# Latent bias additions moved from VectorE to ScalarE, and the attention's value operand narrowed from 64 to 33 columns per head

## The chip, the cores and the metric

The kernel runs on the 8 cores of one Trainium2 chip. Every core does the same program on one of 8 sequences; the cores exchange nothing. The metric is the device time of the slowest core, in microseconds.

## The reference

One layer of a transformer with latent attention, 16 heads of 64, latent width 32, sequence length 2048, model width 1024:

```python
xn = layernorm(x)                                   # [8, 2048, 1024], one [2048, 1024] per core
q, k, v = heads(xn @ c_attn_w.T + c_attn_b)         # 16 heads of 64
q_lat = q @ q2l_w.T + q2l_b                         # 32 wide
k_lat, v_lat = k @ kv2l_w.T + kv2l_b, v @ kv2l_w.T + kv2l_b
q_lat = q_lat * cos + rotate_half(q_lat) * sin      # k_lat in the same way
att = softmax(causal((q_lat @ wqk_w.T + wqk_b) @ k_lat.T * 32**-0.5))
y = (att @ v_lat) @ l2o_w.T + l2o_b
s = y @ cproj_w.T + cproj_b
ffn = (silu(xn @ wg.T / 127) * (xn @ wu.T / 127)) @ wd.T / 127
out = x + s * silu(ffn)
```

## The kernel before

Each instruction is appended by a helper `E(engine, ...)` to its engine's list, with the resources it reads and writes; the waits follow from these, and every engine works its list strictly in the order in which the program was written. All transfers are issued by SyncE, in one order. The stages on a core:

1. **Layer norm** (lines 437 to 484): 16 tiles of 128 rows. A tile is loaded into a staging buffer (one of three: `wf0`, `wf1` and `xstage3`, which covers `wpb0` and `wpb1`), summed on VectorE (L450), squared on ScalarE (L452), scaled on VectorE (L470), transposed on TensorE (L474) and copied to `xnT` by ScalarE (L480).
2. **Attention**, by 8 groups of two heads (A and B). For group g: `emit_qkv_prep(g)`, then the attention proper of the group before, `emit_pass3(g-1)`, then `emit_prep_b(g)`. The last group's `emit_pass3(7)` stands alone at the end.
   - `emit_qkv_prep`: weights loaded (L516) and cast on VectorE (L518), 96 matmuls (L525) for q, k and v, evacuated with a bias by VectorE (L534). Then, for each of 4 chunks of 512 tokens, three latent projections (L556, L560, L564); the bias of q (L568) and of k (L580) is added, PSUM to SBUF in float32, into `latq` and `latk` (two buffers each, by the parity of the chunk); two multiplications with the cosine and sine tables and an addition follow for q (L571, L574, L577) and for k (L583, L586, L589), all on VectorE. The bias of v is added on ScalarE (L592).
   - `emit_prep_b`: the 32x32 product on q (L618, evacuated by ScalarE, L632), the transposes of v (L625), and 8 copies on VectorE (L641 for head A, L643 for head B) into `aug_v`. There each of 16 key blocks has 128 columns: 32 of head A, a column of ones, 31 of zeros, and the same for head B.
   - `emit_pass3`: for each of 4 query blocks j and each key block i up to the diagonal: the scores of both heads (L671, L677, 32 rows of the array each), two exponentials on ScalarE (L682, L685), on the diagonal two masks on VectorE (L689, L692), and, two key blocks later, the products with the values (L697 for head A into PSUM bank `PG`, L703 for head B into `PD`), whose row 32 is the softmax's denominator. At the end of a query block VectorE copies out denominators and values (L724 to L745); the next block's first stretch holds their logarithm and exponential on ScalarE (L729, L733), and an epilogue (L752 to L771) follows.
3. **Output projection** (L809), **gate and up** (L866) and **down projection** with the final product and sum (L929 to L947).

Of the kernel before, what the change touches and what calls it, by code (L numbers as in the profile page):

```python
# [8 lines left out]
F32 = mybir.dt.float32  # L9
BF16 = mybir.dt.bfloat16  # L10
I32 = mybir.dt.int32
AF = mybir.ActivationFunctionType
ALU = mybir.AluOpType
# [10 lines left out]
NCT = C // 128  # L24
# [203 lines left out]
def build_nc(taps=(), upto="p5", ngroups=NG, p1stage="full", gmode="full"):  # L228
# [21 lines left out]
    tapout("qkvt", [128, 3 * T], BF16)  # L250
    tapout("aug_q", [64, T], BF16)
    tapout("aug_k", [64, T], BF16)
    tapout("aug_v", [128, 16 * 128], BF16)
    tapout("ylr", [64, 512], BF16)
    tapout("latq0", [128, 512], F32)
    tapout("latk0", [128, 512], F32)
# [17 lines left out]
    with es:  # L274
        sb = {}
        def alloc(name, shape, dt):
            t = es.enter_context(nc.sbuf_tensor(name, shape, dt))
            sb[name] = t
            return t
# [21 lines left out]

        wbuf_b = alloc("wbuf_b", [128, 2048], BF16)

        ones64_b = alloc("ones64_b", [128, 256], BF16)
        rtmp0 = alloc("rtmp0", [128, 512], F32)
        rtmp1 = alloc("rtmp1", [128, 512], F32)
        xn_bufs = [rtmp0[:].bitcast(BF16), rtmp1[:].bitcast(BF16)]
# [12 lines left out]
        qkvt = [{k: carve(T) for k in "qkv"} for _ in range(2)]  # L320
        aug_q = [carve(T) for _ in range(2)]
        aug_k = [carve(T) for _ in range(2)]
        aug_v = [carve(16 * 128) for _ in range(2)]
        latq = [carve(1024).bitcast(F32) for _ in range(2)]
        latk = [carve(1024).bitcast(F32) for _ in range(2)]
        rvb = [carve(512) for _ in range(4)]
# [5 lines left out]
        rsc = carve(2048).bitcast(F32)  # L332
        rsrow = rsc[0:1, :]
        rlrow = rsc[32:33, :]
        hilo = rsc[64:65, :].bitcast(BF16)
        rb_f = carve(1024).bitcast(F32)
        ytmp_f = carve(1024).bitcast(F32)
        wf0 = carve(2048).bitcast(F32)
        wf1 = carve(2048).bitcast(F32)
        wpb01 = carve(2048)  # L340
        wpb0 = wpb01[:, 0:1024]
        wpb1 = wpb01[:, 1024:2048]
        xstage3 = wpb01.bitcast(F32)
        yT = arena2[:, 0:NG * T]
        gate_b = arena2[:, 0:T]
        up_b = arena2[:, T:2 * T]
# [38 lines left out]
        E = em.emit  # L385
# [32 lines left out]
        for pp in range(2):  # L418
            rav0 = res("aug_v%d" % pp)
            E("vector", lambda e, pp=pp: e.memset(aug_v[pp], 0.0),  # L420
              writes=[rav0], inc="dv")
            for col in (32, 96):
                ap = aug_v[pp].rearrange("p (k m) -> p k m", k=16)[:, :, col:col + 1]
                E("vector", lambda e, ap=ap: e.memset(ap, 1.0),
                  writes=[rav0], inc="dv")
# [1 line left out]
        rxnT = res("xnT")  # L427
        epscol = st_f[:, 159:160]
        E("vector", lambda e: e.memset(epscol, EPS), writes=[res("eps")], inc="dv")
        p0ev = []  # L430
        E("vector", lambda e: e.memset(ones64_b[64:65, 0:256], 0.0),
          writes=[res("ones64")], inc="dv")
        E("vector", lambda e: e.memset(ones64_b[64:65, 0:64], 1.0),
          writes=[res("ones64")], inc="dv")
        E("vector", lambda e: e.memset(ones64_b[64:65, 192:256], 1.0),
          writes=[res("ones64")], inc="dv")
        for tt in range(NT):
            bi = tt % 3
            wfp = (wf0, wf1, xstage3)[bi]
            rwf = res(("wf0", "wf1", "wpbx")[bi])  # L440
            xn_b = xn_bufs[tt % 2]
            jk_b = xn_b
            rxn = res("xn_b%d" % (tt % 2))
            st = st_f[:, tt * 8:tt * 8 + 8]
            rst = res("st%d" % tt)
            E("sync", lambda e, d=wfp, s=dram["x"][tt * 128:(tt + 1) * 128, :]:
              e.dma_start(out=d, in_=s), writes=[rwf], inc="dL", amt=16)
            if p0ev:
                p0ev.pop(0)()
            E("vector", lambda e, s=wfp, st=st: e.reduce_sum(st[:, 0:1], s, axis=AX.X),  # L450
              reads=[rwf], writes=[rst], inc="dv")
            E("scalar", lambda e, s=wfp, st=st, jk_b=jk_b: e.activation(  # L452
                jk_b, s, AF.Square, accum_out=st[:, 1:2]),
              reads=[rwf], writes=[rxn, rst], inc="sc")
            E("vector", lambda e, st=st: e.tensor_scalar(
                st[:, 2:3], st[:, 0:1], st[:, 0:1], 1.0 / (C * C), ALU.mult, ALU.mult),
              reads=[rst], writes=[rst], inc="dv")
            E("vector", lambda e, st=st: e.tensor_scalar(
                st[:, 3:4], st[:, 1:2], 1.0 / C, st[:, 2:3], ALU.mult, ALU.subtract),
              reads=[rst], writes=[rst], inc="dv")  # L460
            E("scalar", lambda e, st=st: e.activation(st[:, 4:5], st[:, 3:4], AF.Ln,
                                                      bias=epscol),
              reads=[rst, res("eps")], writes=[rst], inc="sc")
            E("scalar", lambda e, st=st: e.activation(st[:, 5:6], st[:, 4:5], AF.Exp,
                                                      scale=-0.5),
              reads=[rst], writes=[rst], inc="sc")
            E("vector", lambda e, st=st: e.tensor_scalar(
                st[:, 6:7], st[:, 0:1], st[:, 5:6], 1.0 / C, ALU.mult, ALU.mult),
              reads=[rst], writes=[rst], inc="dv")
            E("vector", lambda e, s=wfp, st=st, xn_b=xn_b: e.tensor_scalar(  # L470
                xn_b[:], s, st[:, 5:6], st[:, 6:7], ALU.mult, ALU.subtract),
              reads=[rwf, rst], writes=[rxn], inc="dv")
            for ct in range(NCT):
                E("tensor", lambda e, ct=ct, xn_b=xn_b: e.transpose(  # L474
                    PT[:, ct * 128:(ct + 1) * 128], xn_b[:, ct * 128:(ct + 1) * 128],
                    ident_b[:]),
                  reads=[rxn, res("ident_b")], writes=[rPT], inc="pe")
            xr = xnT[:].rearrange("p (c t) -> p c t", c=NCT)[:, :, tt * 128:(tt + 1) * 128]
            def ev(xr=xr, tt=tt):
                E("scalar", lambda e, xr=xr: e.copy(xr, PT[:, 0:1024].rearrange(  # L480
                    "p (c t) -> p c t", c=NCT)),
                  reads=[rPT], writes=[rxnT, res("xnT%d" % (tt // 4))], inc="sc")
            p0ev.append(ev)
        while p0ev:
            p0ev.pop(0)()
        if "xnT" in dbg:
            E("gpsimd", lambda e: e.dma_start(out=dbg["xnT"], in_=xnT[:]),
              reads=[rxnT], inc="dG", amt=16)

        alias_seed(res("rtmp0"), res("xn_b0"))  # L490
        alias_seed(res("rtmp1"), res("xn_b1"))
        alias_seed(res("wpb0"), res("wpbx"))
        alias_seed(res("wpb1"), res("wpbx"))
        ryT = res("yT")
        pending = [None]
        pending_sc = []
# [1 line left out]
        def emit_qkv_prep(g):  # L498
# [46 lines left out]
            for ch in range(4):  # L545
# [19 lines left out]
                    VL[0:64, :], wlat_v_b[:], qkvt[p]["v"][:, sl], start=True,  # L565
                    stop=True, skip_group_check=True),
                  reads=[res("wlat_v_b"), rv], writes=[rVL], inc="pe")
                E("vector", lambda e, lq=lq, QL=QL: e.tensor_scalar(  # L568
                    lq[:, 0:512], QL[:], blat_f[:, 0:1], None, ALU.add),
                  reads=[rQL, res("blat")], writes=[rlq], inc="dv")  # L570
                E("vector", lambda e, sl=sl, lq=lq: e.tensor_mul(  # L571
                    rtmp0[0:64, :], lq[0:64, 0:512], cos_f[:, sl]),
                  reads=[rlq, res("cos")], writes=[rt0], inc="dv")
# [3 lines left out]
                E("vector", lambda e, rp_=rp_: e.tensor_add(  # L577
                    rp_[:, 0:512], rtmp0[0:64, :], rtmp1[0:64, :]),
                  reads=[rt0, rt1], writes=[rrp], inc="dv")
                E("vector", lambda e, lk=lk, KL=KL: e.tensor_scalar(  # L580
                    lk[:, 0:512], KL[:], blat_f[:, 1:2], None, ALU.add),
                  reads=[rKL, res("blat")], writes=[rlk], inc="dv")
                E("vector", lambda e, sl=sl, lk=lk: e.tensor_mul(  # L583
                    rtmp0[0:64, :], lk[0:64, 0:512], cos_f[:, sl]),
                  reads=[rlk, res("cos")], writes=[rt0], inc="dv")
# [24 lines left out]
        def emit_prep_b(g):  # L610
# [18 lines left out]
            for ch in range(4):  # L629
                sl = slice(ch * 512, (ch + 1) * 512)  # L630
                WB, rWB = wbank[ch]
                E("scalar", lambda e, sl=sl, p=p, WB=WB: e.activation(  # L632
                    aug_q[p][0:64, sl], WB[0:64, :], AF.Identity, bias=bwqk_f[:]),
                  reads=[rWB, res("bwqk")], writes=[raq], inc="sc")
                srcT = PT[:, ch * 256:ch * 256 + 256].rearrange(
                    "p (k m) -> p k m", k=4)
                dstA = aug_v[p].rearrange("p (k m) -> p k m", k=16)[
                    :, ch * 4:(ch + 1) * 4, 0:32]
                dstB = aug_v[p].rearrange("p (k m) -> p k m", k=16)[
                    :, ch * 4:(ch + 1) * 4, 64:96]  # L640
                E("vector", lambda e, d=dstA, s=srcT[:, :, 0:32]: e.tensor_copy(d, s),  # L641
                  reads=[rPT], writes=[rav], inc="dv")
                E("vector", lambda e, d=dstB, s=srcT[:, :, 32:64]: e.tensor_copy(d, s),  # L643
                  reads=[rPT], writes=[rav], inc="dv")
# [10 lines left out]
        def emit_pass3(g):  # L655
# [6 lines left out]
            for j in range(4):  # L662
                ni = 4 * j + 4
                avq = []
                for i in range(ni):
# [29 lines left out]
                    def em_av(i=i, j=j, qoff=qoff, N=N, ip=ip, p=p,  # L695
                              rpa=rpa, rpb=rpb):
                        E("tensor", lambda e: e.matmul(  # L697
                            PG[0:64, qoff - 512 * j:qoff - 512 * j + N],
                            aug_v[p][:, i * 128:i * 128 + 64], pt_A[ip][:, 0:N],
                            start=(i == 0), stop=(i == 4 * j + 3),  # L700
                            skip_group_check=True),
                          reads=[rav, rpa], writes=[rPG], inc="pe")
                        E("tensor", lambda e: e.matmul(  # L703
                            PD[0:64, qoff - 512 * j:qoff - 512 * j + N],
                            aug_v[p][:, i * 128 + 64:(i + 1) * 128], pt_B[ip][:, 0:N],
                            start=(i == 0), stop=(i == 4 * j + 3),
                            skip_group_check=True),
                          reads=[rav, rpb], writes=[rPD], inc="pe")
# [279 lines left out]
```

How the kernel before makes its waits and increments, by code:

```python
                def body(eng):  # L103
                    waited = {}
                    for fn, ws, inc, amt in evs:
                        need = {}
                        for (sn, val) in ws:
                            if owner[sn] == engname == "tensor":
                                continue
                            if waited.get(sn, 0) < val and need.get(sn, 0) < val:
                                need[sn] = val
                        for sn, val in need.items():
                            eng.wait_ge(sems[sn], val)
                            waited[sn] = val
                        ins = fn(eng)
                        if inc is not None:
                            ins.then_inc(sems[inc], amt)
# [838 lines left out]
        def _final_wait(e):  # L956
            ins = None
            for pn, cnt in em.queue_totals("dL"):
                if cnt:
                    ins = e.wait_ge(sems[pn], cnt)
            for pn, cnt in em.queue_totals("dG"):
                if cnt:
                    ins = e.wait_ge(sems[pn], cnt)
            return ins
```

## Time and profile before

| | |
|---|---|
| time, median of 3 runs | 1817.32 us (1816.19 to 1819.08) |
| the profiled execution | 1819.08 us, of which the slowest core's span is 1817.6 us |
| spans of the cores | 1781.7 to 1817.6 us |
| busy on the slowest core | TensorE 1419.2 us (78%), VectorE 649.0 us (36%), ScalarE 605.2 us (33%) |
| layer norm; attention; rest (slowest core) | to about 120 us; to about 1221 us; to the end |

A share of busy time is a mean over stages with different limits; what matters for an edit is which wait ends last in the stage in which it lies. The pages' line numbers are those of the kernel before; PE is TensorE, PEld its weight loads, DVE is VectorE, ACT is ScalarE.

### The profile page before, as it was taken

The numbers are of one execution on the slowest core, as the hardware profiler recorded it, in microseconds if no ns is written. First come the engines' busy times: TensorE is split into PE (matmuls) and PEld (weight loads), VectorE is DVE, ScalarE is ACT, GpSimd is POOL, SyncE is SP. The second block draws the span as 40 slices with busy tenths as digits, with TensorE's granted clock in tenths as the row PEclk, the third lists the DMA queues.
The fourth block names the chain that finished last, engine by engine and source line by source line (L and its number), as shares of the span: only waits on it lengthen the run. The fifth ranks groups of instructions, "written<-read, shape, count | busy, mean of one in ns | idle before, by whom it ended". The sixth has DMA issues, their size and how long they took to land.

```text
span 1817.6 us, 17862 instructions; the slowest of 8 cores (1781.7 to 1817.6 us)
## 1 busy us (share of the span) xinstructions
PE 1419.2 (78%) x5152; PEld 512.3 (28%) x5152; DVE 649.0 (36%) x1241; ACT 605.2 (33%) x1106; POOL 0.2 (0%) x4
## 2 busy tenths in 40 slices
PE   0135588588598598587588688879999999999998
PEld 0111222122122122222222222224444444434443
DVE  3436633632622633633632633321122222212222
ACT  2421154154144154154154155544333333311101
POOL 0000000000000000000000000000000000000000
PEclk9997855755755755755755855559999999998889
DMA  3211000000000000000000100002222222244443
GB/s 101 86 64 35 24 1 12 24 1 12 24 1 12 24 1 12 24 1 12 24 1 8 28 0 1 0 24 59 93 70 82 74 78 81 71 128 132 134 139 116
DMA packets 19072, 82.24 MB, mean 45 GB/s; under 512 B 2914, under 2 KB 3492, under 8 KB 15780
## 3 DMA queue, kind: packets, MB, share of 16 engines
q1 hardware_dynamic: 18980, 81.11, 14.4%
q8 instruction: 46, 0.75, 0.2%
q14 instruction: 46, 0.38, 0.1%
HBM read 72.72 MB, written 8.39 MB: 45 GB/s over the span
## 4 chain that ended last, share of the span: by engine, by line
PE 69%; DVE 19%; issue 7%; ACT 3%; DMA 1%; DVEq 1%; SPq 0%; ACTq 0%
PE SA L866 9%; PE PG L697 7%; PE PD L703 6%; PE SA L671 6%; PE PA L525 6%; PE SA L929 5%; PE PB L525 5%; PE PB L866 5%; PE PA L866 5%; PE SA L752 3%; PE SA L756 3%; PE PA L929 3%; PE PB L929 3%; PE PA L809 2%; PE PB L809 2%
## 5 line engine op out<-in xcount | busy, mean ns | idle before, releaser
L682 ACT ACTIVATE arena<-SA 128x512 bf16<-128x512 f32 (+1 forms) x320 | 170.4, 533 | 250.3 <-DVE arena L768 133.5
L697 PE MATMUL PG<-arena 128*64 128x512 bf16 (+1 forms) x320 | 181.0, 566 | 58.4 <-DVE arena L692 33.4
L671 PE MATMUL SA<-arena 32*128 32x512 bf16 (+1 forms) x320 | 169.7, 532 | 18.3 <-DVE arena L761 9.6
L703 PE MATMUL PD<-arena 128*64 128x512 bf16 (+1 forms) x320 | 177.2, 563 | 4.9 <-DVE arena L745 4.5
L866 PE MATMUL SA<-xnT,wbuf_b 128*128 128x512 bf16 x768 | 173.6, 379 | 0.0
L525 PE MATMUL PA<-xnT,arena 128*128 128x512 bf16 x384 | 104.1, 420 | 55.9 <-DVE arena L518 55.9
L689 DVE TENSOR_TENSOR arena<-arena,mask_b 128x128 bf16<-128x128 bf16 x128 | 28.5, 223 | 288.3 <-ACT arena L682 287.0
L592 ACT ACTIVATE arena<-SA,blat_f 64x512 bf16<-64x512 f32 x32 | 21.8, 681 | 322.3 <-PE SA L564 322.3
L677 PE MATMUL PB<-arena 32*128 32x512 bf16 (+2 forms) x160 | 82.3, 515 | 44.2 <-DVE arena L568 44.2
L866 PEld LDWEIGHTS SA<-xnT,wbuf_b 128*128 128x128 bf16 x768 | 75.1, 98 | 90.6
L474 PE MATMUL PT<-ident_b,rtmp 128*128 128x128 bf16 x128 | 16.2, 307 | 103.9 <-DVE rtmp L470 103.9
L671 PEld LDWEIGHTS SA<-arena 32*128 32x128 bf16 x320 | 31.4, 98 | 230.9 <-issue 230.4
L525 PE MATMUL PB<-xnT,arena 128*128 128x512 bf16 x384 | 96.1, 395 | 0.0
L685 ACT ACTIVATE arena<-PB 128x512 bf16<-128x512 f32 (+2 forms) x160 | 81.4, 509 | 41.8 <-PE SA L671 41.8
L866 PE MATMUL PB<-xnT,wbuf_b 128*128 128x512 bf16 x384 | 90.7, 379 | 0.0
L866 PE MATMUL PA<-xnT,wbuf_b 128*128 128x512 bf16 x384 | 90.7, 379 | 0.0
L677 PE MATMUL SBo<-arena 32*128 32x512 bf16 (+1 forms) x160 | 89.2, 557 | 0.1
L685 ACT ACTIVATE arena<-SBo 128x512 bf16<-128x512 f32 (+1 forms) x160 | 88.6, 554 | 0.1
L697 PEld LDWEIGHTS PG<-arena 128*64 128x64 bf16 x320 | 42.4, 133 | 160.5 <-issue 149.0
L525 PEld LDWEIGHTS PA<-xnT,arena 128*128 128x128 bf16 x384 | 38.3, 104 | 111.9 <-issue 77.8
L761 DVE COPY arena<-SA 128x512 f32<-128x512 f32 x32 | 22.1, 692 | 130.7 <-PE SA L756 130.7
L534 DVE TENSOR_SCALAR arena<-PA,bqkv_f 128x512 bf16<-128x512 f32 x48 | 36.0, 751 | 89.1 <-PE PA L525 89.1
(126 smaller groups left out, 1709.1 us busy)
## 6 DMA issues: line engine op xcount, KB each, us to landing
arena<-wqkv SPq DMA_DIRECT2D x24, 512.0 KB, 4.4
wbuf_i<-wg SPq DMA_DIRECT2D x24, 512.0 KB, 4.3
arena<-wu SPq DMA_DIRECT2D x24, 512.0 KB, 4.3
arena<-wd SPq DMA_DIRECT2D x8, 1536.0 KB, 14.0
arena<-x SPq DMA_DIRECT2D x16, 512.0 KB, 3.6
xnT<-xT SPq DMA_DIRECT2D x8, 1024.0 KB, 9.5
out<-xnT SPq DMA_DIRECT2D x8, 1024.0 KB, 6.0
arena<-wcproj SPq DMA_DIRECT2D x8, 512.0 KB, 4.5
```

What stands on the lines that cost most here:

```text
L525: E("tensor", lambda e, ps=ps, c=c, ch=ch, wpb=wpb: e.matmul(ps[:], wpb[:, c * 128:(c + 1) * 128], xnT[:, c * T + ch * 512: c * T + ch * 5 ...
L671: E("tensor", lambda e, i=i, qoff=qoff, N=N, p=p, SAp=SAp: e.matmul(SAp[:, 0:N], aug_k[p][0:32, i * 128:(i + 1) * 128], aug_q[p][0:32, qof ...
L677: E("tensor", lambda e, i=i, qoff=qoff, N=N, p=p, SBp=SBp: e.matmul(SBp[:, 0:N], aug_k[p][32:64, i * 128:(i + 1) * 128], aug_q[p][32:64, q ...
L682: E("scalar", lambda e, N=N, ip=ip, SAp=SAp: e.activation(pt_A[ip][:, 0:N], SAp[:, 0:N], AF.Exp, scale=SCL), reads=[rSAp], writes=[rpa], i ...
L685: E("scalar", lambda e, N=N, ip=ip, SBp=SBp: e.activation(pt_B[ip][:, 0:N], SBp[:, 0:N], AF.Exp, scale=SCL), reads=[rSBp], writes=[rpb], i ...
L697: E("tensor", lambda e: e.matmul(PG[0:64, qoff - 512 * j:qoff - 512 * j + N], aug_v[p][:, i * 128:i * 128 + 64], pt_A[ip][:, 0:N], start=( ...
L703: E("tensor", lambda e: e.matmul(PD[0:64, qoff - 512 * j:qoff - 512 * j + N], aug_v[p][:, i * 128 + 64:(i + 1) * 128], pt_B[ip][:, 0:N], s ...
L752: E("tensor", lambda e: e.matmul(SA0[:], onesA_f[:], rsrow[:, 0:512], start=True, stop=False, skip_group_check=True), reads=[res("onesA"), ...
L756: E("tensor", lambda e: e.matmul(SA0[:], onesB_f[:], rsrow[:, 512:1024], start=False, stop=True, skip_group_check=True), reads=[res("onesB ...
L809: E("tensor", lambda e, ps=ps, c=c, ch=ch, wpb=wpb: e.matmul(ps[:], wpb[:, c * 128:(c + 1) * 128], yT[:, c * T + ch * 512: c * T + ch * 51 ...
L866: E("tensor", lambda e, ps=ps, c=c, ch=ch, w=wslice: e.matmul(ps[:], w[:, c * 128:(c + 1) * 128], xnT[:, c * T + ch * 512: c * T + ch * 51 ...
L929: E("tensor", lambda e, ps=ps, k=k, ch=ch, wdb=wdb: e.matmul(ps[:], wdb[:, k * 128:(k + 1) * 128], arena1[:, k * T + ch * 512: k * T + ch ...
```

## The change

Four edits:

- the bias additions of q and k in the latent stage go from VectorE (`tensor_scalar`) to ScalarE (`activation` with Identity and a bias column), 64 instructions in all;
- `aug_v` is packed: 66 columns to a key block (32 of A, ones, 32 of B, ones) in place of 128, so that L697 and L703 take 33 stationary columns where they took 64, and head B's columns begin at the odd column 33;
- the layer norm stages its input in two buffers, `wf0` and `wf1`, in place of three, and the copies to `xnT` are written right behind the transposes in place of one tile later;
- an unused tensor of ones, its three memsets, and an unused view go away.

```diff
-        ones64_b = alloc("ones64_b", [128, 256], BF16)
...
-        aug_v = [carve(16 * 128) for _ in range(2)]
+        aug_v = [carve(16 * 66) for _ in range(2)]
...
-        wpb01 = carve(2048)
-        wpb0 = wpb01[:, 0:1024]
-        wpb1 = wpb01[:, 1024:2048]
-        xstage3 = wpb01.bitcast(F32)
+        wpb0 = carve(1024)
+        wpb1 = carve(1024)
...
-            for col in (32, 96):
+            for col in (32, 65):
...
-        p0ev = []
-        E("vector", lambda e: e.memset(ones64_b[64:65, 0:256], 0.0),
-          writes=[res("ones64")], inc="dv")
...
-            bi = tt % 3
-            wfp = (wf0, wf1, xstage3)[bi]
-            rwf = res(("wf0", "wf1", "wpbx")[bi])
+            bi = tt % 2
+            wfp = wf0 if bi == 0 else wf1
+            rwf = res("wf0" if bi == 0 else "wf1")
...
-            if p0ev:
-                p0ev.pop(0)()
...
-            def ev(xr=xr, tt=tt):
-                E("scalar", lambda e, xr=xr: e.copy(xr, PT[:, 0:1024].rearrange(
-                    "p (c t) -> p c t", c=NCT)),
-                  reads=[rPT], writes=[rxnT, res("xnT%d" % (tt // 4))], inc="sc")
-            p0ev.append(ev)
-        while p0ev:
-            p0ev.pop(0)()
+            E("scalar", lambda e, xr=xr: e.copy(xr, PT[:, 0:1024].rearrange(
+                "p (c t) -> p c t", c=NCT)),
+              reads=[rPT], writes=[rxnT, res("xnT%d" % (tt // 4))], inc="sc")
...
-                E("vector", lambda e, lq=lq, QL=QL: e.tensor_scalar(
-                    lq[:, 0:512], QL[:], blat_f[:, 0:1], None, ALU.add),
-                  reads=[rQL, res("blat")], writes=[rlq], inc="dv")
+                E("scalar", lambda e, lq=lq, QL=QL: e.activation(
+                    lq[:, 0:512], QL[:], AF.Identity, bias=blat_f[:, 0:1]),
+                  reads=[rQL, res("blat")], writes=[rlq], inc="sc")
...
-                E("vector", lambda e, lk=lk, KL=KL: e.tensor_scalar(
-                    lk[:, 0:512], KL[:], blat_f[:, 1:2], None, ALU.add),
-                  reads=[rKL, res("blat")], writes=[rlk], inc="dv")
+                E("scalar", lambda e, lk=lk, KL=KL: e.activation(
+                    lk[:, 0:512], KL[:], AF.Identity, bias=blat_f[:, 1:2]),
+                  reads=[rKL, res("blat")], writes=[rlk], inc="sc")
...
-                    :, ch * 4:(ch + 1) * 4, 64:96]
+                    :, ch * 4:(ch + 1) * 4, 33:65]
...
-                            PG[0:64, qoff - 512 * j:qoff - 512 * j + N],
-                            aug_v[p][:, i * 128:i * 128 + 64], pt_A[ip][:, 0:N],
+                            PG[0:33, qoff - 512 * j:qoff - 512 * j + N],
+                            aug_v[p][:, i * 66:i * 66 + 33], pt_A[ip][:, 0:N],
...
-                            PD[0:64, qoff - 512 * j:qoff - 512 * j + N],
-                            aug_v[p][:, i * 128 + 64:(i + 1) * 128], pt_B[ip][:, 0:N],
+                            PD[0:33, qoff - 512 * j:qoff - 512 * j + N],
+                            aug_v[p][:, i * 66 + 33:(i + 1) * 66], pt_B[ip][:, 0:N],
```

## Rows read from the trace of the kernel before

**Rows 1.** The page: the granted TensorE clock in 40 slices, and the chain's shares.

```profile
PEclk9997855755755755755755855559999999998889
...
PE 69%; DVE 19%; issue 7%; ACT 3%; DMA 1%; DVEq 1%; SPq 0%; ACTq 0%
```

**Rows 2.** Timeline, a latent stage: start, duration (us), engine, line, [idle before <-releaser].

```profile
205.37 0.38 PE L556 MATMUL PA<-arena,wlat_q_b 128*128 128x512 bf16 x1
...
206.38 0.74 DVE L568 TENSOR_SCALAR arena<-PA,blat_f 128x512 f32<-128x512 f32 x1
...
207.23 0.68 DVE L571 TENSOR_TENSOR rtmp<-arena 64x512 f32<-64x512 f32 x1
...
207.94 0.69 DVE L574 TENSOR_TENSOR rtmp<-arena 64x512 f32<-64x512 f32 x1
...
208.73 0.68 DVE L577 TENSOR_TENSOR arena<-rtmp 64x512 bf16<-64x512 f32 x1
209.34 0.74 DVE L580 TENSOR_SCALAR arena<-PG,blat_f 128x512 f32<-128x512 f32 x1
210.18 0.68 DVE L583 TENSOR_TENSOR rtmp<-arena 64x512 f32<-64x512 f32 x1
...
230.03 0.21 DVE L689 TENSOR_TENSOR arena<-arena,mask_b 128x128 bf16<-128x128 bf16 x1
...
230.38 0.61 PE L697 MATMUL PG<-arena 128*64 128x512 bf16 x1 [4.70 <-DVE arena L692]
```

**Rows 3.** Groups by line: count, busy us, mean ns of one, idle before.

```profile
L703 PEld LDWEIGHTS PD<-arena 128*64 128x64 bf16 x320 | 48.4, 151 | 22.5 <-issue 16.7
...
L724 DVE COPY arena<-PG 1x512 f32<-1x512 f32 x32 | 21.8, 682 | 1.5 <-PE PD L703 0.5
...
L815 ACT ACTIVATE s_b<-PA,bcproj_f 128x512 bf16<-128x512 f32 x16 | 11.0, 687 | 26.2 <-PE PA L809 24.9 <-PE PB L809 1.3
...
L643 DVE COPY arena<-PT 128x128 bf16<-128x128 bf16 x32 | 7.2, 225 | 3.3
```

**Rows 4.** Timeline, from the layer norm's last two tiles to the first projection.

```profile
112.01 0.81 DVE L470 TENSOR_SCALAR rtmp<-arena,st_f 128x1024 bf16<-128x1024 f32 x1
...
117.99 0.81 DVE L470 TENSOR_SCALAR rtmp<-arena,st_f 128x1024 bf16<-128x1024 f32 x1
118.94 25.50 SPq L517 DMA_DIRECT2D arena<-wqkv  x5
...
119.06 1.01 PE L474 MATMUL PT<-ident_b,rtmp 128*128 128x128 bf16 x8 [4.97 <-DVE rtmp L470]
...
123.70 3.57 PE L525 MATMUL PA<-xnT,arena 128*128 128x512 bf16 x8 [3.63 <-DVE arena L518]
```

**Rows 5.** The page's transfers: count, KB each, median us from issue to landing.

```profile
arena<-x SPq DMA_DIRECT2D x16, 512.0 KB, 3.6
```

**Rows 6.** Timeline of TensorE in the attention: at half the clock, then at the full one.

```profile
258.39 0.60 PE L671 MATMUL SA<-arena 32*128 32x512 bf16 x1
...
258.93 0.64 PE L697 MATMUL PG<-arena 128*64 128x512 bf16 x1
...
259.36 0.63 PE L703 MATMUL PD<-arena 128*64 128x512 bf16 x1
...
402.04 0.23 PE L671 MATMUL SA<-arena 32*128 32x128 bf16 x1
...
402.19 0.35 PE L697 MATMUL PG<-arena 128*64 128x384 bf16 x1
```

**Rows 7.** Windows: busy time by engine, then granted clock, DMA share and GB/s.

```profile
290.00:300.00 10.00, 9.44 (x29) 2.59 (x28) 2.96 (x10) 4.82 (x11) 0.00 (x0) 0.67 0.01 2
1170.00:1180.00 10.00, 9.38 (x31) 2.72 (x29) 2.53 (x10) 4.17 (x11) 0.00 (x0) 0.66 0.00 0
```

**Rows 8.** Windows of the down projection, the same columns: core 6, then core 4.

```profile
1617.00:1818.00 201.00, 193.62 (x763) 81.18 (x760) 47.54 (x71) 19.11 (x32) 0.00 (x0) 0.84 0.46 137
...
1617.00:1818.00 201.00, 157.06 (x717) 71.25 (x730) 45.76 (x70) 18.51 (x31) 0.00 (x0) 0.98 0.34 126
```

More of the change, by code:

```diff
@@ L252, in build_nc @@
     tapout("aug_k", [64, T], BF16)
-    tapout("aug_v", [128, 16 * 128], BF16)
+    tapout("aug_v", [128, 16 * 66], BF16)
     tapout("ylr", [64, 512], BF16)
@@ L334, in build_nc @@
         rlrow = rsc[32:33, :]
-        hilo = rsc[64:65, :].bitcast(BF16)
         rb_f = carve(1024).bitcast(F32)
@@ L429, in build_nc @@
         E("vector", lambda e: e.memset(epscol, EPS), writes=[res("eps")], inc="dv")
-        p0ev = []
-        E("vector", lambda e: e.memset(ones64_b[64:65, 0:256], 0.0),
-          writes=[res("ones64")], inc="dv")
[L433 to L436, printed above, removed]
         for tt in range(NT):
-            bi = tt % 3
-            wfp = (wf0, wf1, xstage3)[bi]
-            rwf = res(("wf0", "wf1", "wpbx")[bi])
+            bi = tt % 2
+            wfp = wf0 if bi == 0 else wf1
+            rwf = res("wf0" if bi == 0 else "wf1")
             xn_b = xn_bufs[tt % 2]
@@ L491, in build_nc @@
         alias_seed(res("rtmp1"), res("xn_b1"))
-        alias_seed(res("wpb0"), res("wpbx"))
-        alias_seed(res("wpb1"), res("wpbx"))
         ryT = res("yT")
```

## The prediction

> **What bounds the kernel now.** I read the strip of the granted clock first, then the chain that ended last, then the timeline of one group, because the four edits lie in three different stages. The strip shows a pattern that repeats eight times: 7 or 8 tenths in a slice with projections, 5 in the attention [rows 1]. So the attention runs at TensorE's lower level, 1.2 GHz, for nearly all its length. The chain is 69% TensorE, but VectorE holds 19% of it [rows 1]; the timeline says where. In the latent stage of a group VectorE starts its first bias addition at 206.38 us and works without a gap until the first mask at 230.03; TensorE stands still until a product with the values, released by a mask, begins at 230.38 after 4.70 us of waiting [rows 2]. That stage is VectorE's alone, 23.65 us, once in each of 8 groups (in group 0 the copies L641 stand where the masks stand). It is where the first edit cuts.
>
> **The additions moved to ScalarE.** On VectorE one addition costs more than its own 0.74 us. From L577 to L580 the starts are 0.61 apart, from L580 to L583 0.84, together 1.45; once the addition is gone, L583 follows L577 as one dependent operation follows another, which is 0.79 (L574 to L577) [rows 2]. Each addition saves 0.66. A chunk's six remaining steps are 0.71 (L571 to L574, independent), 0.79, 0.79, 0.71, 0.79, 0.79 = 4.58 us, where a chunk now takes (230.03 - 206.38)/4 = 5.91.
>
> Will ScalarE deliver? The nearest instruction is L815, the same Identity with a bias column on 128x512 from PSUM, 0.687 us [rows 3]. Three of these in a chunk (q, k, and v as now) are 2.06 us, against 4.58. The first can start when the projection that began at 205.37 and took 0.38 has ended, about 205.85; it ends at 206.54, and L571 starts at about 206.64 instead of 207.23 [rows 2]. From there four chunks take 18.32, less 0.18 since the last step is to an independent mask (0.61, not 0.79): masks at 224.78, not 230.03. That is 5.25 us a group, 42.0 us in eight.
>
> What is queued behind the moved instructions? ScalarE works in order, and `latk` has two buffers: the addition of k in chunk 3 must wait until L586 of chunk 1 has read its buffer, at about 206.64 + 4.58 + 3.00 + 0.69 = 214.9. It, v's bias, and then the exponentials of the attention queue behind that wait, so the first exponential starts at about 216.3. Six of them (three key blocks, all that fit the three buffers) are needed by the masks at 224.8; at 0.69 each they are done by 220.5. So 4 us of cover are left, and the masks stay the last to come. Were that cover gone, each microsecond beyond it would cost one per group. The lower bound of this term: if VectorE's steps after a ScalarE producer were each as slow as after one of its own additions (0.84 instead of 0.79, twice a chunk), 3.2 us less, 38.8.
>
> Does a page speak against it? The Trainium skill, "ScalarE: Activation LUTs", Rules for kernel authors, says to keep additions on VectorE, which it calls up to about three times faster per element in bf16. Rows do not bear that out here: 0.687 against 0.74 us, as the source is float32 in PSUM. By the page's factor the addition would take some 2.2 us and ScalarE 5.1 us a chunk; the total would come out near 1790 us, which is the case "ScalarE sets the pace" below.
>
> **The layer norm's end.** With three buffers the first weight load went into `wf0`, which tile 15 had used; it was issued at 118.94, right after tile 15's scaling (117.99 + 0.81), and the first projection began 4.76 us later, at 123.70 [rows 4]. With two buffers tile 15 is in `wf1` and `wf0` is free after tile 14's scaling, 112.82. The load then lands before 118.8; the cast, at most 4.76 - 3.6 = 1.2 us by the load's 3.6 [rows 4, 5], follows tile 15's scaling and ends by 120.0, and the last transposes end at 120.07 [rows 4]. The first projection starts there: 3.6 us gained, once. Between 0, if the load is late, and 3.6; I take 3.6.
>
> Inside the layer norm one buffer less means that tile t+2 is loaded after tile t is scaled. The scalings are 5.98 us apart (112.01 to 117.99) and a load takes 3.6 [rows 4, 5], so it lands 2.4 us before VectorE, busy with tile t+1's scaling, can sum it. Hidden by tile t+1's work; without that cover each of 14 tiles would pay what the load exceeds 5.98 by. The moved copy to `xnT` changes nothing: ScalarE's own list holds the same instructions in the same order, and so does SyncE's. The removed and shortened memsets run while VectorE waits for the first input tile; zero.
>
> **The packed values.** The streamed columns stay: L697 to L703 is 0.43 us for 512 columns at the lower clock [rows 6], and a narrower output doesn't shorten that. What can shrink is the weight load. The gap from a score to L697 is 258.93 - 258.39 - 0.43 = 0.11 us at half the clock, and 402.19 - 402.04 less a quarter of 0.43 halved again (128 columns, doubled clock), 0.15 - 0.05 = 0.10, at the full one [rows 6]. If loading 64 columns stood in that gap, it would have halved with the clock; it moved by 0.01. So I take 0. The upper bound of the gain: were the whole gap load, and in proportion to its columns, 31/64 x 0.11 x 320 = 17 us.
>
> The page "TensorE: Matmul & The Clock Gate" of the Trainium skill, section LDWEIGHTS, makes a load's time its columns over 1.2 GHz: 31 columns fewer is 26 ns, 8 us over 320 exposed loads. The gap that doesn't follow the clock speaks against its being exposed; it is a rival below.
>
> There is a loss on VectorE: L643 now writes from an odd column of 2-byte elements. It takes 225 ns for 128 elements, where the 512 elements of L724 take 682 [rows 3]. At a nanosecond an element L724's pace would give about 0.29 us for 128, so L643 now runs faster than that pace and may fall to it: 0.06 us x 32, 2.0 us, all between the transposes and the next group's first cast, where nothing covers it. Between 0 and 7.2 (each copy doubled); I take 2.0.
>
> **The sum**, against the profiled execution's 1819.1 us (span 1817.6 and 1.5 around it): -42.0 - 3.6 + 2.0 = -43.6, so 1775.5. That execution was 1.8 us over the median of the three shown; on the median the forecast is 1774 us.
>
> **The rivals.**
>
> *The clock loses its short full stretches.* In six 10 us windows of the attention, the first and the last shown, the mean clock is 0.67 or 0.66 [rows 7]: about 3.4 us of each at 2.4 GHz, at the end of a query block where products with the values stand close together. Narrower products could fail to raise it. For it: the clock rises only in such places. Against it: rows and streamed columns are unchanged. Price: at most 3.4 us each, 20 us; half to all of it gives 1784 to 1794.
>
> *Shorter weight loads show.* For it, only that 33 is fewer than 64. A third of the bound or more: 6 to 17 us, 1757 to 1768.
>
> *ScalarE sets the pace*, or its queue holds the exponentials back. It needs 4.58 us for three activations, 1.5 each, against 0.687 [rows 3]. With two at 2.2 and one at 0.69 a chunk takes 5.1, and the gain is 0.8 x 32 = 26 us: about 1790.
>
> *The 33-column loads are slow*, on the other side. L703's load now takes 151 ns, hidden under L697 [rows 3]. If loads of 66 bytes from odd columns took twice as long or lost their cover, 640 of them at 0.14 us would cost 90 us: 1864. It decides at 43.6/640 = 68 ns a load. Against it: only the start and the width of a row change.
>
> *The down projection's clock.* On core 6 it is 0.84, on core 4 0.98 [rows 8]. Nothing in the change touches it, but what runs before it does change; with 0.98 on all cores 201 x (1 - 0.84/0.98) = 29 us would go: 1745.
>
> **How the numbers follow.** Forecast 0.62, its own range 1768 to 1780 (the additions' 3.2, the seam's 3.6, the copies' 2.0). Clock stretches lost 0.14; shorter loads 0.10; ScalarE's pace 0.04; slow loads 0.05; the down projection 0.05. The range 1758 to 1790 holds the forecast, nearly all of the shorter loads and half of the lost stretches, 0.62 + 0.10 + 0.08 = 0.80. Only the slow loads end slower, or by a smaller price at no change; 0.2% (3.6 us) is about what a measurement of this kernel can tell from no change. Faster 0.92, same 0.03, slower 0.05.
>
> **What would show it.** Right: L571 of chunk 0 0.6 us earlier in its stage; 18.1 us from it to the first mask or L641; ScalarE idle between chunks; the first projection at about 120.1; L697 to L703 still 0.43 and the gap before L697 still 0.11; L643 near 0.29. Wrong: VectorE waiting for ScalarE within chunks, a first product with the values released by an exponential, a wider spacing of L697 and L703, or the attention's clock at 0.50 throughout.

## The result and the profile after

The changed kernel takes 1753.7 us in the median of its executions, against 1817.7 for the kernel before; the ratio is 0.9588, 95% interval 0.9538 to 0.9639. The forecast was 1774, range 1758 to 1790: the direction was right, the gain 20 us too small. One thing must be known to read the ratio: on this chip some cores ran the down projection at a mean clock of 0.84 (in the profiled executions 0, 1, 6 and 7 before and 2 to 5 after; two of the twelve executions after had none and took 1728), which is 29 us for either kernel, while on the three chips where all further kernels ran no profiled core did. On one of these, side by side, before takes 1792.35 us and the changed kernel 1729.47, ratio 0.9649 (0.9625 to 0.9672). Like with like the change is therefore worth 63 to 64 us.

| median over the cores, us | before | after | difference | forecast |
|---|---|---|---|---|
| first projection starts (mean over the cores) | 125.0 | 121.5 | -3.5 | -3.6 |
| eight latent stages, from the first latent projection to the first mask (group 0: first copy) | 197.3 | 155.9 | -41.4 | -42.0 |
| the eight copies of the values, group 0 | 2.50 | 2.53 | +0.03 | 2.0 for all groups |
| attention proper, all groups, with what follows up to the next projection | 681.0 | 664.3 | **-16.7** | 0 |
| of this, time at 2.4 GHz | 23.9 | 49.5 | +25.6 | 0 |

Page of after, slices and chain; they answer to [rows 1]:

```profile
PEclk9997855756756756656656655579999999988889
...
PE 71%; DVE 19%; issue 5%; ACT 3%; DMA 1%; DVEq 1%; ACTq 0%; SPq 0%
```

VectorE keeps its 19% of a shorter chain. The sixes that stand where [rows 1] had only fives are slices that hold a part of a projection stage (the one from 525.8 us has 12.1 us at 2.4 GHz, none of it in the attention), so they say nothing of the attention; its time at 2.4 GHz is in the table.

Timeline of after, core 3, one latent stage (answers to [rows 2]):

```profile
197.16 0.38 PE L537 MATMUL PA<-arena,wlat_q_b 128*128 128x512 bf16 x1
...
197.69 0.69 ACT L549 ACTIVATE arena<-PA,blat_f 128x512 f32<-128x512 f32 x1 [31.23 <-PE PA L537]
...
198.48 0.68 DVE L552 TENSOR_TENSOR rtmp<-arena 64x512 f32<-64x512 f32 x1 [0.23 <-ACT arena L549]
...
203.07 0.68 DVE L552 TENSOR_TENSOR rtmp<-arena 64x512 f32<-64x512 f32 x1
...
206.86 0.69 ACT L561 ACTIVATE arena<-PD,blat_f 128x512 f32<-128x512 f32 x1 [1.61 <-DVE rtmp L567]
...
208.28 0.60 ACT L663 ACTIVATE arena<-SA 128x512 bf16<-128x512 f32 x1
...
210.26 0.43 ACT L666 ACTIVATE arena<-SBo 128x256 bf16<-128x256 f32 x1
...
216.67 0.21 DVE L670 TENSOR_TENSOR arena<-arena,mask_b 128x128 bf16<-128x128 bf16 x1
...
217.02 0.58 PE L678 MATMUL PG<-arena 128*33 128x512 bf16 x1 [7.14 <-DVE arena L673]
```

A chunk takes 203.07 - 198.48 = 4.59 us (forecast 4.58), and from L552 to the first mask it is 18.19 (forecast 18.14). ScalarE's addition of k for chunk 3 does wait for a buffer (206.86), and the exponentials behind it; the six that the masks need are done at 210.69, 6 us before the masks come. A mask still releases the first product with the values.

Timeline of after, core 3, the end of the layer norm (answers to [rows 4]):

```profile
114.97 7.22 SPq L498 DMA_DIRECT2D arena<-wqkv  x3
...
120.37 0.81 DVE L457 TENSOR_SCALAR rtmp<-arena,st_f 128x1024 bf16<-128x1024 f32 x1
121.10 0.68 DVE L499 CAST arena<-arena 128x1024 bf16<-128x1024 f32 x1
121.43 1.01 PE L461 MATMUL PT<-ident_b,rtmp 128*128 128x128 bf16 x8 [5.32 <-DVE rtmp L457]
122.23 1.06 PE L506 MATMUL PA<-xnT,arena 128*128 128x512 bf16 x2
```

The first weight load is issued a tile earlier, the cast stands right behind the last scaling, and the first projection starts 1.86 us after that scaling's start, where it took 123.70 - 117.99 = 5.71 before [rows 4] (means over the cores: 1.98 and 5.88).

Timeline of TensorE in the attention of after at half the clock (answers to [rows 6]), then groups by line (answer to [rows 3]):

```profile
247.77 0.60 PE L652 MATMUL SA<-arena 32*128 32x512 bf16 x1
...
248.31 0.61 PE L678 MATMUL PG<-arena 128*33 128x512 bf16 x1
248.71 0.63 PE L684 MATMUL PD<-arena 128*33 128x512 bf16 x1
```

```profile
L684 PEld LDWEIGHTS PD<-arena 128*33 128x33 bf16 x320 | 37.9, 118 | 24.5 <-issue 22.2
L678 PEld LDWEIGHTS PG<-arena 128*33 128x33 bf16 x320 | 35.0, 109 | 181.6 <-issue 177.7
...
L624 DVE COPY arena<-PT 128x128 bf16<-128x128 bf16 x32 | 7.4, 232 | 3.3
```

From a score to head A's product it is still 0.54 us, as in [rows 6], but from head A's to head B's 0.40 where it was 0.43. The odd column costs a copy 7 ns (232 against 225 in [rows 3]). The narrow loads are not slow: head B's takes 118 ns where it took 151 [rows 3].

Windows of the down projection, first core 3, then core 0 of after (columns as in [rows 7]):

```profile
1555.00:1752.00 197.00, 190.95 (x754) 80.15 (x752) 47.53 (x71) 19.11 (x32) 0.00 (x0) 0.84 0.46 137
...
1528.00:1725.00 197.00, 186.00 (x854) 83.60 (x851) 52.82 (x78) 25.76 (x44) 0.00 (x0) 0.98 0.40 150
```

The same two clocks as in [rows 8], on other cores; the slowest core still pays.

### The profile page after: what moved, and what is told of

It is laid out like the page before. It is cut to its first block, busy times and chain, and to the rows that moved or that the text cites. A ratio compares the mean times of both kernels' runs of the same rounds, so it can differ in the third digit from the quotient of the medians.

```text
span 1752.8 us, 17963 instructions; the slowest of 8 cores (1711.1 to 1752.8 us)
## 1 busy us (share of the span) xinstructions
PE 1383.8 (79%) x5152; PEld 491.9 (28%) x5152; DVE 604.4 (34%) x1174; ACT 645.6 (37%) x1170; POOL 0.2 (0%) x4
## 4 chain that ended last, share of the span: by engine, by line
PE 71%; DVE 19%; issue 5%; ACT 3%; DMA 1%; DVEq 1%; ACTq 0%; SPq 0%
PE SA L847 9%; PE PG L678 7%; PE PD L684 7%; PE SA L652 6%; PE PA L506 6%; PE SA L910 6%; PE PB L506 5%; PE PB L847 5%; PE PA L847 5%; PE SA L733 3%; PE PA L910 3%; PE PB L910 3%; PE SA L737 3%; PE PA L790 2%; PE PB L790 2%
## 5 line engine op out<-in xcount | busy, mean ns | idle before, releaser
L678 PE MATMUL PG<-arena 128*33 128x512 bf16 (+1 forms) x320 | 173.7, 543 | 77.4 <-DVE arena L673 50.9
L652 PE MATMUL SA<-arena 32*128 32x512 bf16 (+1 forms) x320 | 164.8, 518 | 60.3 <-ACT arena L573 40.8
L684 PE MATMUL PD<-arena 128*33 128x512 bf16 (+1 forms) x320 | 175.5, 557 | 5.0 <-DVE arena L726 4.6
L549 ACT ACTIVATE arena<-PA,blat_f 128x512 f32<-128x512 f32 x16 | 11.0, 688 | 239.1 <-PE PA L537 238.9
L658 PE MATMUL SBo<-arena 32*128 32x512 bf16 (+1 forms) x160 | 85.5, 534 | 1.2
L678 PEld LDWEIGHTS PG<-arena 128*33 128x33 bf16 x320 | 35.0, 109 | 181.6 <-issue 177.7
```

Of the source, the lines that this page charges most:

```text
L652: E("tensor", lambda e, i=i, qoff=qoff, N=N, p=p, SAp=SAp: e.matmul(SAp[:, 0:N], aug_k[p][0:32, i * 128:(i + 1) * 128], aug_q[p][0:32, qof ...
L658: E("tensor", lambda e, i=i, qoff=qoff, N=N, p=p, SBp=SBp: e.matmul(SBp[:, 0:N], aug_k[p][32:64, i * 128:(i + 1) * 128], aug_q[p][32:64, q ...
L678: E("tensor", lambda e: e.matmul(PG[0:33, qoff - 512 * j:qoff - 512 * j + N], aug_v[p][:, i * 66:i * 66 + 33], pt_A[ip][:, 0:N], start=(i ...
L684: E("tensor", lambda e: e.matmul(PD[0:33, qoff - 512 * j:qoff - 512 * j + N], aug_v[p][:, i * 66 + 33:(i + 1) * 66], pt_B[ip][:, 0:N], sta ...
```

## The experiments

Besides the forecast's terms, 16.7 us of the attention wanted a cause. Four theories: the narrower products cause it (W); the shorter latent stage puts the attention elsewhere in time, and it then gets more stretches at 2.4 GHz (P); the attention itself is faster whatever stands ahead (S); and for W, only one of the two weight loads is exposed (L). All times below are from three chips, on which before takes 1791.9 to 1793.8 us; each ratio is to before on the same chip. Stage times are medians over the eight cores of the one profiled execution of each kernel.

### One part of the change at a time

`adds_only` is before with the two additions on ScalarE and nothing else; `pack_only` is before with 66 columns to a key block:

```diff
-        aug_v = [carve(16 * 128) for _ in range(2)]
+        aug_v = [carve(16 * 66) for _ in range(2)]
...
-                            PG[0:64, qoff - 512 * j:qoff - 512 * j + N],
-                            aug_v[p][:, i * 128:i * 128 + 64], pt_A[ip][:, 0:N],
+                            PG[0:33, qoff - 512 * j:qoff - 512 * j + N],
+                            aug_v[p][:, i * 66:i * 66 + 33], pt_A[ip][:, 0:N],
...
```

`after_wide` is after with the 128 columns of before; `aligned33` is after with 33 columns to a product that stay at the even places of before (stride 128).

> The kernel before with the 64 additions of q's and k's bias on ScalarE, and nothing else. Theory W (the 20 us beyond the forecast come from the narrower value products): the latent stages shrink by 41 us (8 x 24.65 to 8 x 19.45), the attention behind them stays at 508 to 511 us in six groups, and the time falls by about 42 us, to 1776 (ratio 0.977). Theory P (they come from the shorter latent stages, which place the attention differently): the attention too falls to about 498, time about 1760.

> The kernel before with only the value operand packed to 33 columns a head. Theory W: latent stages as before, 197 us; attention of six groups about 498 in place of 509, last stretch 167 in place of 172.5; time about 16 us less, 1801 (0.991); 12 or more short full-clock stretches in the attention of a core where before had 6 to 8. Theory P: attention as before, 1817.

> The changed kernel with the value operand back at 64 columns a head, 128 to a key block. Theory W: 1772 us, attention 509. Theory P: 1753 as the changed kernel, attention 498.

> The changed kernel with 33 columns a head, but at the old places (128 to a key block, head B at column 64, an even one). If the number of columns counts and not the packing: the same as the changed kernel, 1753 us (0.96), and L643's copies back at 225 ns from 232. If packing counts (fewer bytes, odd column): apart from it by more than 4 us.

| kernel | time | ratio (95%) | latent stages | attention | of it at 2.4 GHz |
|---|---|---|---|---|---|
| `adds_only` | 1745.28 | 0.9742 (0.9725 to 0.9759) | 156.0 | 673.2 | 41.0 |
| `pack_only` | 1785.78 | 0.9967 (0.9954 to 0.9980) | 197.3 | 671.3 | 34.1 |
| `after_wide` | 1737.84 | 0.9701 (0.9684 to 0.9718) | 156.0 | 670.3 | 44.4 |
| `aligned33` | 1728.99 | 0.9647 (0.9629 to 0.9666) | 156.0 | 662.8 | 51.2 |

The whole of the latent stage's gain is the additions' (156.0 with the wide operand too). The first projection starts at 125.2 us in the mean of the cores with `adds_only`, at 122.2 with `after_wide`: the seam belongs to the buffers. Aligned columns give the time of packed ones, so the width matters and the packing doesn't. And the time at 2.4 GHz grows with the additions alone, from 23.9 to 41.0 us, where not one instruction of the attention differs from before: W can't be all. It grows with the packing alone too, to 34.1, where the latent stages are as long as before: a shorter stage isn't needed for it. The two parts' gains in the attention, 7.8 and 9.7 us, add up to 17.5, near the 16.7 of both together.

### Which weight load is exposed

`a33_b64` is after with 33 columns for head A and 64 for head B, `a64_b33` the reverse:

```diff
...
-                            PD[0:33, qoff - 512 * j:qoff - 512 * j + N],
+                            PD[0:64, qoff - 512 * j:qoff - 512 * j + N],
...
```

> The changed kernel with the old column places and 33 columns for head A alone, head B with 64. Theory L (only the load ahead of head A's product, behind the scores, is exposed; head B's lies under head A's product): spacing from head A's to head B's product 0.406 us as in the changed kernel. If head B's load is what shows: 0.429 as before.

> The mirror of the run with 33 columns for head A alone: 64 for head A, 33 for head B, old places. Theory L (head B's load lies under head A's product): spacing from head A's to head B's product back at 0.429 us, and the 4 us that the regression gives the narrow operand gone. Otherwise 0.406.

Timeline of TensorE, `a33_b64`, then `a64_b33`:

```profile
248.33 0.60 PE L652 MATMUL SA<-arena 32*128 32x512 bf16 x1
...
248.87 0.61 PE L678 MATMUL PG<-arena 128*33 128x512 bf16 x1
249.27 0.63 PE L684 MATMUL PD<-arena 128*64 128x512 bf16 x1
```

```profile
245.15 0.60 PE L652 MATMUL SA<-arena 32*128 32x512 bf16 x1
...
245.68 0.63 PE L678 MATMUL PG<-arena 128*64 128x512 bf16 x1
246.11 0.63 PE L684 MATMUL PD<-arena 128*33 128x512 bf16 x1
```

The spacing from head A's to head B's product is 0.40 when A has 33 columns and 0.43 when it has 64, whatever B has; over all products of 512 columns at half the clock the medians are 406 and 428 ns. So L holds: only head A's load, the first after a score, is exposed. Its price doesn't stand in the gap ahead of the product, where the prediction looked for it. Timeline of head A's load in before, at half the clock, then at the full one; then in after, at half the clock:

```profile
258.93 0.13 PEld L697 LDWEIGHTS PG<-arena 128*64 128x64 bf16 x1 [0.44 <-issue]
...
402.19 0.11 PEld L697 LDWEIGHTS PG<-arena 128*64 128x64 bf16 x1
```

```profile
248.31 0.11 PEld L678 LDWEIGHTS PG<-arena 128*33 128x33 bf16 x1 [0.44 <-issue]
```

The load's record starts with that of its product (258.93 both, [rows 6]), not ahead of it, so the product's record begins before its weights are all in, and it is head B's product that comes later with a longer load. The load does not halve with the clock either: 0.13 us at half the clock, 0.11 at the full one. The difference shows behind products of 512 and of 384 columns (321 and 299 ns to the next), 256 of the 320, and not behind the narrower ones (107 and 213 ns at either width). The times fit, though one execution can't carry them: 1732.92 us for `a33_b64` in its profiled execution (ratio 0.9657, 0.9616 to 0.9699), 1736.74 in the only one of `a64_b33`.

### Where the attention falls

`pad2`, `pad4` and `pad7` are `adds_only` with so many additions on VectorE, whose results nothing uses, at the end of each latent stage; `apad1` and `apad3` are after with one and three:

```diff
...
+            for _ in range(1):
+                E("vector", lambda e: e.tensor_add(
+                    rtmp0[0:64, :], rtmp0[0:64, :], rtmp1[0:64, :]),
+                  reads=[res("rtmp0"), res("rtmp1")], writes=[res("rtmp0")], inc="dv")
...
```

> The additions alone on ScalarE, with two extra dependent VectorE additions (0.79 us each, results unused) at the end of every latent stage, 1.6 us a group. Theory P (how often the attention runs at the full clock depends on the length of the stage ahead of it): the time differs from 1745 us plus 12.6 by several us in either direction, and the full-clock time in the attention differs from 41 us. Theory S (it depends on what the attention itself does): 41 us of it as before the padding, time 1745 + 12.6 = 1758.

> The same with four extra additions, 3.2 us a group. Theory P: again another amount of full-clock time in the attention; theory S: 41 us, time 1745 + 25.3 = 1770.

> The same with seven, 5.5 us a group, so that the latent stages are as long as before (24.9 against 24.65 us) while the additions stay on ScalarE. Theory P: the full-clock time in the attention falls back to about 24 us and the time to that of the kernel before, 1792 plus 2. Theory S: it stays at 41 us and the time is about 1745 + 44 = 1789, of which the attention 673 us where before has 681.

> The kernel after with one extra, unused addition on VectorE at the end of each group's latent stage (0.79 us a group, 6.3 us in all, so the latent stages are 162 us). If a shorter stage as such gives the attention more time at full clock, that time falls by about 3 us from the 48 of the kernel after and goes on falling with more additions. If only the place of the query blocks' ends decides, it moves without order between 30 and 55. Time 1734 to 1745.

> The same with three extra additions a group (19 us in all, latent stages 175 us). By the length of the stage: full-clock time about 40 us or less, below that of one addition. By the place of the ends alone: anywhere from 30 to 55, not below that of one addition as a rule. Time 1748 to 1757.

| kernel | time | latent stages | attention | of it at 2.4 GHz |
|---|---|---|---|---|
| `adds_only` | 1745.28 | 156.0 | 673.2 | 41.0 |
| `pad2` | 1762.99 | 168.6 | 676.9 | 30.7 |
| `pad4` | 1769.32 | 181.2 | 673.3 | 34.1 |
| `pad7` | 1788.25 | 199.8 | 676.3 | 30.7 |
| after (`after_again`) | 1729.47 | 156.0 | 664.1 | 47.8 |
| `apad1` | 1730.86 | 162.0 | 657.5 | 54.6 |
| `apad3` | 1749.43 | 175.3 | 662.0 | 47.8 |

The times of `pad2` and `pad4` are medians of two executions, those of `pad7`, `apad1` and `apad3` are of one each. Each addition costs about 0.8 us a group in the latent stage, as laid down. The time at 2.4 GHz has no order: one addition more than after gives the most of all kernels, three as much as none. `pad2` falls from 41.0 to 30.7 without a change in the attention, so S falls; `pad7`, whose stage is as long as that of before, doesn't fall back to before's 23.9, though single cores of it do (20.5 to 37.5). So "the shorter the stage, the more" falls too. What is left, by elimination and not by a test of its own, is that it matters where in time the attention comes to lie. The cores of one execution, which run the same program, bear that out: in after core 1 got 81.9 us at 2.4 GHz and took 648.6 us for the attention, core 2 got 44.4 and took 667.5, half a us less for each us.

Windows of whole attention stretches show the price (columns as in [rows 7]). Two groups of before (core 6), two of after (core 3), the same group of after on cores 1 and 2, and one of `apad1` (core 4):

```profile
360.05:445.96 85.91, 72.35 (x195) 18.66 (x195) 27.35 (x70) 44.42 (x85) 0.00 (x0) 0.52 0.00 1
496.82:584.24 87.42, 74.40 (x194) 19.39 (x195) 27.33 (x70) 44.42 (x85) 0.00 (x0) 0.50 0.00 1
```

```profile
340.27:423.11 82.84, 68.43 (x195) 16.37 (x196) 27.31 (x70) 44.41 (x85) 0.00 (x0) 0.54 0.00 1
469.27:553.80 84.53, 70.93 (x195) 16.88 (x196) 27.37 (x70) 44.42 (x85) 0.00 (x0) 0.52 0.00 1
```

```profile
598.48:678.17 79.69, 64.05 (x195) 15.42 (x196) 27.31 (x70) 44.40 (x85) 0.00 (x0) 0.61 0.00 1
...
598.88:682.36 83.48, 68.35 (x194) 16.47 (x196) 27.30 (x70) 44.39 (x85) 0.00 (x0) 0.54 0.00 1
```

```profile
474.00:556.79 82.79, 68.38 (x195) 16.38 (x196) 27.31 (x70) 44.40 (x85) 0.00 (x0) 0.54 0.00 1
```

The stretches take 87.4 us at a mean clock of 0.50 and 85.9 at 0.52 before; after, with the narrower products, 84.5 at 0.52, 82.8 and 83.5 at 0.54 and 79.7 at 0.61; VectorE's and ScalarE's busy times don't move. On core 3 of after the groups have 0.52 or 0.54; on core 4 of `apad1` every one has 0.54. A least-squares fit over the 136 cores of all 17 profiles, with two terms, gives 0.52 us less for each us at 2.4 GHz and 3.9 us less for 33 columns in head A's product, with 2.3 us left over (standard deviation; without the three kernels of the next section 0.52, 4.2 and 1.5). For after that is 0.52 x 25.6 = 13.3 from the clock and 3.9 from the load, 17.2 against the 16.7 measured. The load's price also follows from its spacing: 22 ns in 256 products are 5.6 us, were all of them at half the clock.

### Versions that might beat both

`after_again` is after itself, the run at 1729.47 us. `k_on_pool` puts the three steps of k's rotation on GpSimd, `k_half_pool` those of chunks 0 and 2 alone; `interleave` leaves all six on VectorE but gives k temporaries of its own and orders them so that no step reads the one just ahead of it:

```diff
-                E("vector", lambda e, sl=sl, lk=lk: e.tensor_mul(
-                    rtmp0[0:64, :], lk[0:64, 0:512], cos_f[:, sl]),
+                E("gpsimd", lambda e, sl=sl, lk=lk: e.tensor_mul(
+                    rtmp0[64:128, :], lk[0:64, 0:512], cos_f[:, sl]),
...
```

> The changed kernel itself, beside the kernel before on one chip and beside the runs below. If its down projection runs at the full clock here, as in the runs of single parts: 1792 less about 64, 1728 us (0.964 to 0.965).

> The changed kernel with k's rotation (two multiplications and an addition of 64x512 float32 in each chunk) on GpSimd, which is idle, in place of VectorE; its temporaries lie in partitions 64 to 127 of the same buffers. VectorE keeps 2.29 us a chunk, the latent stage would be 9.2 us if GpSimd took no longer than that. If a GpSimd operation takes 1.5 times VectorE's 0.68 us and more, GpSimd sets the stage: 3 x 1.1 = 3.4 us a chunk, 14 us a stage in place of 19.4, 43 us less: 1685. If it takes 2 times and more (over 1.53 us each, 4.58 a chunk): no gain or a loss.

> The same for chunks 0 and 2 alone. VectorE keeps 2 x 4.58 + 2 x 2.29 = 13.7 us a stage, GpSimd has 6 operations over the whole of it: even at 2.2 us each it keeps up. 5.7 us a stage less, 46 us: 1682, if the two engines do not slow each other; if their access to the shared memory collides, less.

> The kernel after, with the rotation of k given temporaries of its own and the six VectorE steps of a chunk written in an order in which no step reads the one just before it (q multiply, sum of the chunk before's k, q multiply, k multiply, q sum, k multiply). In the trace of before independent steps start 0.61 or 0.71 us apart, dependent ones 0.79; a chunk should take 4 x 0.71 + 2 x 0.61 = 4.06 us in place of 4.58, so the eight latent stages fall from 156 us to about 139 to 141, by 15 to 17 us. If the attention behind it is unchanged the time is 1712 to 1715. By theory P (the attention's own time depends on when it starts) it may differ from that by the full-speed time it then gets: 30 to 55 us at full clock, each worth half a us, so 1710 to 1723. If VectorE's steps are as slow for another reason than the dependence (its reads of float32 tables), the stage stays at 156 and the time at 1729.

`k_on_pool` takes 1749.28 us (0.9758, 0.9741 to 0.9775), `k_half_pool` 1738.38 (0.9698, 0.9679 to 0.9717): both slower than after, with latent stages of 163.0 and 165.0 us where after has 156. Timeline of `k_on_pool`:

```profile
199.91 0.69 DVE L554 TENSOR_TENSOR rtmp<-arena 64x512 f32<-64x512 f32 x1 [0.23 <-ACT arena L551]
200.59 1.26 POOL L567 TENSOR_TENSOR rtmp<-arena 64x512 f32<-64x512 f32 x1 [30.90 <-ACT arena L563]
200.63 1.77 DVE L557 TENSOR_TENSOR rtmp<-arena 64x512 f32<-64x512 f32 x1
201.92 1.60 POOL L570 TENSOR_TENSOR rtmp<-arena 64x512 f32<-64x512 f32 x1
202.50 1.56 DVE L560 TENSOR_TENSOR arena<-rtmp 64x512 bf16<-64x512 f32 x1
```

VectorE's step takes 0.69 us alone and 1.77 as soon as GpSimd works beside it; over all groups VectorE's three steps take 1.35 (the first of each group still alone), 1.61 and 1.57 us in the mean on core 4, GpSimd's 1.49 to 1.60. The Trainium skill, "GPSIMD Engine Reference", section Specifications, says that GpSimd shares its SBUF interfaces with VectorE and contends with VectorE's instructions of two SBUF inputs. These steps are such, and the trace agrees: 1.77 us against 0.69.

`interleave` takes 1727.3, 1730.1 and 1739.7 us (ratio 0.9671, 0.9623 to 0.9718), no better than after. Its latent stages fall to 146.2 us. Timeline of VectorE in `interleave`:

```profile
205.43 0.68 DVE L559 TENSOR_TENSOR rtmp<-arena 64x512 f32<-64x512 f32 x1
206.14 0.69 DVE L576 TENSOR_TENSOR arena<-rtmp 64x512 bf16<-64x512 f32 x1
206.75 0.68 DVE L564 TENSOR_TENSOR rtmp<-arena 64x512 f32<-64x512 f32 x1
...
209.62 0.68 DVE L559 TENSOR_TENSOR rtmp<-arena 64x512 f32<-64x512 f32 x1
```

A chunk takes 4.19 us where after takes 4.59: the dependence was what made steps 0.79. The expected 4.06 was too low, since only one of the two steps behind a bf16 result starts 0.61 later, the other 0.71. That is 9.8 us off the eight stages, but the attention behind them got 37.5 us at 2.4 GHz instead of 47.8 and took 668.9 us instead of 664.1: half is given back, and the rest, 5 us, is within what its three times differ among themselves. No version here is measurably faster than the changed kernel.

## Why the prediction fell short

**The additions** were right in mechanism and size: 41.4 of 42.0 us. The row of L815 priced ScalarE's addition to the nanosecond (688 against 687), and the wait for `latk` came as described, with cover left.

**The layer norm's end** was right: 3.5 of 3.6 us. From the last scaling it gained 3.9 us; the tiles, taken as unchanged, came 6.02 us apart where it was 5.97 (means over the cores), some 0.7 us in all.

**The odd column** was mis-sized: 7 ns a copy in place of 63, 0.2 us in place of 2.0. The pace of another copy was the wrong neighbour.

**The clock** is the failed step that cost most. The attention's time at 2.4 GHz was a term of the sum that was never written down, and so taken as fixed. The rival "the clock loses its short full stretches" had the right place, but one sign only: it took the stretches of before as the most there are. Its price was an upper bound, 3.4 us for a stretch of 3.4; the fit gives 0.52 us for each us. With 49.5 us at 2.4 GHz in place of 23.9 some 13 us were gained, most of the 20 that were missing, and `adds_only` shows that such a gain comes without any change in the attention. What decides which ends of query blocks get such a stretch stays open: `pack_only`, the padded kernels and the cores of one execution show that it moves with small shifts in time, and that the stage's length doesn't order it.

**The packed values** is the other failed step. It read the gap ahead of L697 as the place where an exposed load would show, found that it doesn't follow the clock, and took 0. The gap is indeed the same before and after (0.54 us from score to product), but both halves of the test were wrong: the load's record starts with the product's and not in the gap, and a load of 64 columns takes 0.13 us at half the clock and 0.11 at the full one, so it would not have halved. The load stood in the spacing of the two products, 0.43 and then 0.40 us, which the same step had taken as the streaming of 512 columns. 22 ns a product and 4 to 6 us in all is what the runs showed, at the low end of the rival "shorter weight loads show" or just under it. The rule quoted there from "TensorE: Matmul & The Clock Gate" of the Trainium skill, section LDWEIGHTS, gives 26 ns for 31 columns as an estimate. The measured 22 ns are near it, for head A's load alone.

**The down projection** kept its 0.84 on four cores of the profiled execution; the rival with 0.98 everywhere came true only on other chips, where it holds for both kernels.

So 1774 less 16.7 for the attention (about 13 the clock, 4 the load) and less 1.8 for the copies is 1755.5; measured 1753.7. This sum was made after the fact, and its last 2 us have no account.

## What to carry to other kernels

Add up the steps of the engine that holds a serial stage by their start-to-start spacing, dependent and independent apart; here that forecast such a move to within 2%. Price a weight load from two widths, at the start of the next product, not from the gap ahead of its own. And where a long stage runs at half TensorE's clock with short stretches at full speed, keep one or two per cent of that stage in the range, on both sides, for any edit that moves its start or its pace.

## What the runs showed of the hardware

- Of two weight loads in a row after a 32-row score, only the first costs time, 22 ns for 31 columns behind products of 384 and 512 columns at half the clock, and it shows in the next product's start.
- The attention with the same instructions took 673 to 681 us in `before`, `adds_only`, `pad2`, `pad4` and `pad7`, and 649 to 668 us on the eight cores of one execution of after; each us at 2.4 GHz is worth half a us.
- A float32 step of 64x512 on VectorE takes 0.69 us alone and 1.6 to 1.8 beside GpSimd, which itself needs 1.3 to 1.6 for it: splitting such work over the two gained nothing here.
